# First stage: normalised tiles turned by DMA transposes on SyncE's queue, x loaded from ScalarE's queue, partner rows from GpSimd's

### What is the reference?

```python
x = x + _L0_attn_ref(_layernorm(x, axis=-1), Wq, bq, Wk, bk, Wv, bv, Wo, bo)
x = x + _L0_ffn_ref(_layernorm(x, axis=-1), qweights, scales, biases,
                    lora_a, lora_b, ln_gamma, ln_beta)
# attention
q = (x @ Wq.T + bq).reshape(b, l, H, HD).transpose(0, 2, 1, 3)   # k, v alike
q = _apply_rope(q, cos, sin); k = _apply_rope(k, cos, sin)
attn = softmax(einsum('bhsd,bhed->bhse', q, k) / sqrt(HD))
out = einsum('bhse,bhed->bhsd', attn, v)   ...   return out @ Wo.T + bo
# _layernorm(x) = (x - m) / sqrt(v + eps)
```

### What was edited?

The normalised tile xn is turned by one DMA transpose per tile, from SyncE's queue, straight into XT. The transposes on PE, ScalarE's copies out of PSUM and the PSUM tile ps_t are gone. The loads of x are issued by ScalarE: eight ahead of its loop, and each later one right after the tile that held its buffer is normalised. The small constants come first in SyncE's queue. The first six groups of partner rows are fetched by GpSimd's queue, with semaphores of their own, ahead of GpSimd's squares. ScalarE writes xn again when the DMA transpose of four tiles before has landed, and a K projection waits for the DMA transposes of its four tiles. The program of PE no longer holds anything between the projections that waits for a later tile.

```diff
@@ -325,7 +325,10 @@
 
             def rope_a(v, p, kind, g, r):
                 c0 = (r % 2) * 1024
-                v.wait_ge(sw_ld[r % 2], 64 * (r // 2 + 1))
+                if r < 6:
+                    v.wait_ge(swg_ld[r % 2], 64 * (r // 2 + 1))
+                else:
+                    v.wait_ge(sw_ld[r % 2], 64 * (r // 2 - 2))
                 v.tensor_tensor(swb[:, c0:c0 + 1024], swb[:, c0:c0 + 1024],
                                 ropS[:, g * 1024:g * 1024 + 1024], ALU.mult)
                 v.tensor_tensor(rope_dst(p, kind, g), raw[:, c0:c0 + 1024],
@@ -411,15 +414,11 @@
-                ps_t = e1.enter_context(nc.psum_tensor("ps_t", [128, 1024], F32))
                 ps_y = e1.enter_context(nc.psum_tensor("ps_y", [128, 1024], F32))
                 ps_b = e1.enter_context(nc.psum_tensor("ps_b", [128, 512], F32))
                 b1 = e1.enter_context(nc.Block())
                 onesf = sqb[:, 0:256].bitcast(F32)
 
-                def tbank(g):
-                    return ps_t[:, (g % 2) * 512:(g % 2) * 512 + 512].bitcast(BF16)
-
                 def ybank(u):
 
                     tile = ps_x if u % 4 < 2 else ps_y
@@ -432,26 +431,34 @@
...
+                def x_load(e, g):
+                    e.dma_start(xt[:, (g % NX) * 1024:(g % NX) * 1024 + 1024],
+                                x_in[g * 128:(g + 1) * 128, :]).then_inc(x_ld[g % NX], 16)
+
                 def p1_sy(sy):
+                    sy.dma_start(mats[:], mats_in).then_inc(c_cols, 16)
+                    sy.dma_start(identf[:], identf_in).then_inc(c_cols, 16)
+                    sy.dma_start(cols[:], cols_in).then_inc(c_cols, 16)
                     for g in range(32):
-                        if g == 2:
-                            sy.dma_start(mats[:], mats_in).then_inc(c_cols, 16)
-                            sy.dma_start(identf[:], identf_in).then_inc(c_cols, 16)
-                            sy.dma_start(cols[:], cols_in).then_inc(c_cols, 16)
-                        if g == 12:
+
+                        sy.wait_ge(x_nrm, g + 1)
+                        sy.dma_start_transpose(
+                            XT3[:, :, g * 128:(g + 1) * 128],
+                            xn[:, (g % 4) * 1024:(g % 4) * 1024 + 1024]
+                            ).then_inc(x_t[g % 4], 16)
+                        if g == 6:
                             sy.dma_start(ropC, ropeC).then_inc(c_rope, 16)
                             sy.dma_start(ropS, ropeS).then_inc(c_rope, 16)
-                        if g >= NX:
-                            sy.wait_ge(x_nrm, g - NX + 1)
-                        sy.dma_start(xt[:, (g % NX) * 1024:(g % NX) * 1024 + 1024],
-                                     x_in[g * 128:(g + 1) * 128, :]).then_inc(x_ld[g % NX], 16)
-
-                        for r in {24: (0, 1), 31: (2, 3)}.get(g, ()):
-                            swap_dma(sy, r)
-                    swap_dma(sy, 4)
-                    swap_dma(sy, 5)
                     sy.wait_ge(c_rope, 32)
                     sy.wait_ge(c_cols, 48)
+
+                def swap_g(g_, r):
+                    if r >= 2:
+                        g_.wait_ge(rope_done, r - 1)
+                    c0 = (r % 2) * 1024
+                    for (a, b) in ((0, 32), (32, 0), (64, 96), (96, 64)):
+                        g_.dma_start(swb[a:a + 32, c0:c0 + 1024],
+                                     raw[b:b + 32, c0:c0 + 1024]).then_inc(swg_ld[r % 2], 16)
 
                 def p1_gp(g_):
                     g_.dma_start(wqk[:, 0:2048], wqk_in[0]).then_inc(wqk_ld[0], 16)
@@ -459,11 +466,14 @@
                     for r in range(5):
 
                         g_.wait_ge(raw_done, r + 1)
+                        swap_g(g_, r)
                         if r >= 2:
                             g_.wait_ge(nm_done, r - 1)
                         c0 = (r % 2) * 1024
                         g_.tensor_tensor(sqb[:, c0:c0 + 1024], raw[:, c0:c0 + 1024],
                                          raw[:, c0:c0 + 1024], ALU.mult).then_inc(sqg_done, 1)
+                    g_.wait_ge(raw_done, 6)
+                    swap_g(g_, 5)
                     g_.dma_start(wqk[:, 2048:4096], wqk_in[1]).then_inc(wqk_ld[1], 16)
                     g_.dma_start(wvb[:, 2048:4096], wv_in[1]).then_inc(wv_ld[1], 16)
                     g_.wait_ge(wqk_ld[1], 16)
@@ -501,17 +511,6 @@
                     t.wait_ge(c_cols, 48)
                     u = 0
                     for k in range(18):
-                        if k < 16:
-                            for g in (2 * k, 2 * k + 1):
-                                t.wait_ge(x_nrm, g + 1)
-                                if g >= 2:
-                                    t.wait_ge(x_t, g - 1)
-                                for c in range(NCH):
-                                    ins = t.transpose(
-                                        tbank(g)[:, c * 128:(c + 1) * 128],
-                                        xn[:, (g % 4) * 1024 + c * 128:
-                                           (g % 4) * 1024 + (c + 1) * 128], identb)
-                                ins.then_inc(x_tp, 1)
                         if k == 1:
                             t.wait_ge(b1_mm, 1)
                             t.matmul(ps_b[:, 0:24], onesf, cols[:, 72:96],
@@ -530,7 +529,8 @@
                                 norm1(t, arg, u)
                             else:
                                 if kind == "K":
-                                    t.wait_ge(x_t, 4 * (arg + 1))
+                                    for i in range(4):
+                                        t.wait_ge(x_t[i], 16 * (arg + 1))
                                 for m in range(16 if kind == "V" else 8):
                                     proj_mm(t, 0, kind, arg, m, u, ybank(u))
                             u += 1
@@ -545,8 +545,10 @@
                     assert u == NFIRST
 
                 def p1_act(s):
+                    for g in range(NX):
+                        x_load(s, g)
                     s.wait_ge(c_cols, 48)
-                    for k in range(18):
+                    for k in range(17):
                         if k < 16:
                             s.wait_ge(x_mv, k + 1)
                             s.activation(lnv[:, 2 * k:2 * k + 2], mv[:, 4 * k:4 * k + 4].rearrange(
@@ -558,17 +560,15 @@
                             s.wait_ge(x_nb, k)
                             for g in (2 * k - 2, 2 * k - 1):
                                 if g >= 4:
-                                    s.wait_ge(x_tp, g - 3)
+                                    s.wait_ge(x_t[g % 4], 16 * (g // 4))
                                 s.activation(xn[:, (g % 4) * 1024:(g % 4) * 1024 + 1024],
                                              xt[:, (g % NX) * 1024:(g % NX) * 1024 + 1024],
                                              AF.Identity, scale=rs[:, g:g + 1],
                                              bias=nb[:, g:g + 1]).then_inc(x_nrm, 1)
-                        if k >= 2:
-                            for g in (2 * k - 4, 2 * k - 3):
-                                s.wait_ge(x_tp, g + 1)
-                                s.activation(XT3[:, :, g * 128:(g + 1) * 128],
-                                             tbank(g).rearrange("p (c t) -> p c t", c=NCH),
-                                             AF.Identity).then_inc(x_t, 1)
+                            for g in (2 * k - 2, 2 * k - 1):
+                                if g + NX < 32:
+                                    s.wait_ge(x_nrm, g + 1)
+                                    x_load(s, g + NX)
                     bound_bias(s, 0)
 
                 def p1_dve(v):
```

More of the change, by code:

```diff
@@ L163, in build_nc @@
         x_nrm = sem("x_nrm")
-        x_tp = sem("x_tp")
-        x_t = sem("x_t")
+        x_t = sems("x_t", 4)
+        swg_ld = sems("swg_ld", 2)
         aux_full = sem("aux_full")
```

### What did one profiled run look like?

How to read it: one execution, slowest core, us unless ns; L and a number is a source line. 1 busy time by engine, 2 the same in 40 slices (tenths; PEclk the granted TensorE clock), 3 DMA queues, 4 the chain that set the end, 5 groups by cost and what they waited for, 6 DMA issues and landing times. The chain is left out here.

```text
span 1881.3 us, 32754 instructions; the slowest of 8 cores (1863.8 to 1881.3 us)
## 1 busy us (share of the span) xinstructions
PE 1670.4 (89%) x10754; PEld 620.3 (33%) x10754; DVE 892.9 (47%) x1415; ACT 1448.4 (77%) x1490; POOL 267.8 (14%) x221
## 2 busy tenths in 40 slices
PE   2668999999999999999999998579985889999799
PEld 1443233233233223223223322112223335445334
DVE  3653644653553663563454465235572433233533
ACT  4565999999999999999999999668836485685480
POOL 0010000000000000000000000023215206118700
PEclk9888999999999999999999999879995899999999
DMA  8434212312221421321321221693323010113203
GB/s 253 134 94 78 73 37 54 78 48 61 70 66 29 88 60 33 81 52 35 85 57 35 68 66 37 139 268 117 114 103 112 1 46 1 57 57 106 96 27 153
DMA packets 69584, 148.93 MB, mean 79 GB/s; under 512 B 8752, under 2 KB 28592, under 8 KB 68400
## 3 DMA queue, kind: packets, MB, share of 16 engines
q1 hardware_dynamic: 50544, 116.68, 19.5%
q0 software_dynamic: 18880, 30.16, 9.3%
HBM read 122.95 MB, written 33.03 MB: 83 GB/s over the span
## 5 line engine op out<-in xcount | busy, mean ns | idle before, releaser
L889 ACT ACTIVATE pp<-ps_s,biasM 128x1024 bf16<-128x1024 f32 x1024 | 1097.2, 1115 | 125.1 <-PE ps_s L723 100.6
L720 PE MATMUL ps_s<-qb,kb 64*128 64x512 bf16 x1024 | 395.5, 388 | 40.5 <-ACT pp L889 36.1
L723 PE MATMUL ps_s<-qb,kb 64*128 64x512 bf16 x1024 | 397.6, 390 | 0.0
L736 PE MATMUL ps_o<-pp,vb 128*64 128x512 bf16 x1024 | 320.4, 395 | 4.6 <-DVE oraw L913 4.5
L738 PE MATMUL ps_o<-pp,vb 128*64 128x512 bf16 x1024 | 320.5, 395 | 0.0
L1189 POOL DMA_DIRECT2D qc<-qwT_in x96 | 51.2, 534 | 1112.5 <-DVE tS L982 1107.6
L746 PE MATMUL ps_d<-pp,mats 128*32 128x512 bf16 x2048 | 206.2, 393 | 0.0
L720 PEld LDWEIGHTS ps_s<-qb,kb 64*128 64x128 bf16 x1024 | 94.5, 93 | 336.9 <-issue 335.9
L283 PE MATMUL ps_x<-XT,wqk 128*128 128x512 bf16 x712 | 204.4, 393 | 0.7 <-issue 0.7
L1375 PE MATMUL ps_m<-hT,rop 128*128 128x512 bf16 x768 | 188.4, 390 | 0.0
L1404 PE MATMUL ps_m<-wl,yb 128*128 128x512 bf16 x768 | 170.5, 379 | 0.0
(11 more groups left out here) (124 smaller groups left out, 1778.2 us busy)
## 6 DMA issues: line engine op xcount, KB each, us to landing
sc<-sT_in SPq DMA_DIRECT2D x96, 256.0 KB
xt<-x_in SPq DMA_DIRECT2D x32, 512.0 KB, 5.1
swb<-raw SPq DMA_DIRECT2D x192, 64.0 KB, 2.0
qc<-qwT_in POOLq DMA_DIRECT2D x96, 128.0 KB, 4.3
w_bf<-wout SPq DMA_DIRECT2D x48, 256.0 KB, 4.6
XT<-x_in SPq DMA_DIRECT2D x16, 512.0 KB, 11.3
x2scr<-XT SPq DMA_DIRECT2D x16, 512.0 KB, 2.7
xr<-x2scr POOLq DMA_DIRECT2D x16, 512.0 KB, 3.6
```

The costliest lines, as they stand in the source:

```text
L720: t.matmul(ps_s[:, o0:o0 + 512], kb[0:64, k0:k0 + 128], qb_[0:64, q0:q0 + 512], start=True, stop=True, tile_position=(0, 0))
L723: t.matmul(ps_s[:, o0 + 512:o0 + 1024], kb[64:128, k0:k0 + 128], qb_[64:128, q0:q0 + 512], start=True, stop=True, tile_position=(64, 0)).t ...
L736: t.matmul(ps_o[0:64, :], vb[:, v0:v0 + 64], pp[:, b0:b0 + 512], start=(kt == 0), stop=(kt == 31), tile_position=(0, 0))
L889: s.activation(pp[:, (j % NPB) * 1024:(j % NPB) * 1024 + 1024], ps_s[:, (j % 2) * 1024:(j % 2) * 1024 + 1024], AF.Exp, bias=biasM[:, p % 2 ...
```

### How long did it take before?

| what | value |
|---|---|
| time, median of 2 runs | 1914.72 us (1885.65 and 1943.8) |
| profiled execution, its own time | 1882.85 us |
| span of the profiled core (core 3) | 1881.3 us |
| busy: PE, ACT, DVE, POOL | 1670.4 (89%), 1448.4 (77%), 892.9 (47%), 267.8 (14%) us |
| PE busy in the stretches 0 to 160 us, by 20 us | 0.00, 5.85, 13.74, 16.61, 9.68, 14.54, 10.33, 14.67 us |
| DVE busy in the same stretches | 4.86, 12.69, 9.37, 8.61, 13.64, 13.58, 10.10, 10.40 us |
| DMA busy share in the same stretches | 0.89, 0.93, 0.59, 0.50, 0.44, 0.35, 0.29, 0.13 |
| DMA, x tile (512 KB): issue to landing | median 5.1 us, 32 loads |
| first projection matmul, first attention matmul | 44.76 us, 158.34 us |

### What did the forecast say?

The first stage, about 158 us, was taken as bounded by a loop between in-order programs, then by DMA. Start 20, DVE work 90 and tail 20 us end it near 130 us: from 1885 to 1857 us, range 1832 to 1945.

### What happened to the run time?

The kernel needs nearly the same time, 0.46% more.

The changed kernel is 0.5% slower: medians 1897.53 us against 1888.60 us, ratio 1.0046 with a 95% interval of 1.0025 to 1.0066. In some executions of either kernel some cores run at a lower clock, so the ratio is taken from the others, and because the profiled execution of the changed kernel was such a one (core 5, 1915.7 us), its lines are read mostly from core 0 (1882.5 us), whose first stage lies at the mean of the eight cores.

A forecast was written before the change was run, and what follows sets the result against it.

The forecast's parts named there:

- a loop between in-order programs: First stage: PE waits 42.3 us for ACT's copies, ACT 46.3 us for DVE's statistics, behind projections PE holds; the change opens it.
- A transpose costs about 2.5 us, 80 us in all: First stage: 32 added DMA transposes of 256 KB, estimated by bytes from the x load, 512 KB in 5.1 us.
- DMA contention: First stage: transposes and loads together stretch DVE's remaining work from about 76 us to about 90 us; end near 130 us.
- The start of the tiles: First stage: the tiles were forecast to start at about 20 us.
- the tail to the bias: End of the first stage: from last normalised tile to end of the bias, about 20 us, forecast to stay.
- the DMA side as the new bound: First stage: DMA engines already busy some 82 us; with 80 us of transposes they fill much of it and bound it.
- The way to the other side: First stage: transposes one by one at 5.1 us, 203 us before attention, about 1930 us; slower by over 2% had 0.30.
- The wait for partner rows: First stage: DVE's 13.2 us of waits for rows that shared the queue of x should shorten.

### Why was the prediction wrong?

The forecast was 1857 us, a gain of 1.5%, from a first stage of 130 us instead of 158. The kernel became 0.5% slower, and the stage did not get shorter: the attention starts at 163.3 us in the mean of the cores, where it started at 156.4. The time lay inside the range of 1832 to 1945 us, on the other side of no change.

The main cause is that the DMA transposes, beside the loads of x, fill the DMA engines. Up to the attention the packets took 82.7 us of the 16 engines' time before and 162.3 us after, in a stage of 163.3 us; from 20 to 140 us their busy share is 1.03 to 1.23 on core 0. The run that shows it is the changed kernel with seven eighths of the loads of x left out from the ninth tile on: with all 32 transposes unchanged, the attention started at 128.5 us and the ratio to the kernel before was 0.9872. Whether the stage waits for the rate of the full engines or for the later landing of each transpose (9.9 us, and 4.4 us in that run, on core 0) was not separated.

Step by step:

- *The first stage is bounded by a loop between in-order programs, which the change opens*: right, but it shows only where the DMA engines have room. VectorE's wait for TensorE's projections, 25.4 us before, was still 19.4 us in the changed kernel, where TensorE waits for transposes instead of copies, and 6.5 us with the loads of x cut (core 3). The stage then came down to 128.5 us, near the forecast 130, which is luck in part, as that run leaves out 11 of the 16.8 MB of x. ScalarE's wait for statistics is no measure of the loop: it was 46.3 us before, 22.2 us after and 36.9 us with the loads cut.
- *A transpose costs about 2.5 us, 80 us in all*: the sum came out, in part by luck. The DMA time rose by 79.6 us, which is 2.5 us for each of 32, but that holds what the packets of transposes and loads lengthen each other by. By the packets of their own queue the transposes took 2.3 us each, and 1.7 us with the loads of x cut.
- *DMA contention stretches the remaining 76 us of work to about 90 us, so the stage ends near 130 us*: this is the step that failed. In the mean of the cores 119.5 us passed from the first normalised tile to the last, where 90 us were forecast; it was 114.3 us before. The start of the tiles (22 us against 20) and the tail to the bias (17 us against 20) came as forecast. The prediction named the DMA side as the new bound, with 82 us of DMA work in the stage and 80 us added, which makes 162 us, and yet put the end at 130 us. By that sum the DMA engines would have needed a share of 1.25 over the whole stage; 0.99 was measured. That 163.3 us came so close to 162 is partly chance, as DMA time is no exact floor: on core 3 it was 1.06 of the stretch, and the other runs lie further off (with plain copies in place of the transposes, 123.9 us of DMA time and the attention at 145.0 us; with the loads of x cut, 100.3 us and 128.5 us). The Trainium skill, "DMA: Bandwidth & Descriptors", section "Issuing engines are not separate DMA queues", says that DMAs started by different engines run on the same 16 DMA engines and interleave. The trace agrees: with the loads of x moved to ScalarE's queue beside the transposes on SyncE's, a load landed after 10.7 us (core 0); with the same queues but TensorE turning the tiles it landed after 5.1 us.
- *The way to the other side is a transpose as long as a whole load of x, 5.1 us, one after another*: the landing times came out longer still (9.9 us), but the transposes overlapped (32 times 9.9 us would be 317 us), and more room for that delay brought nothing. With eight buffers of normalised tiles instead of four, ScalarE no longer waited for transposes, and the attention started at 170.8 us, later still.
- *The wait for partner rows should get shorter*: it did with the queues moved and TensorE turning the tiles, from 13.2 us to 2.7 us on core 3. With the DMA transposes it did not: 25.3 us on that core, and 11.0 us on core 0 (12.0 before). On GpSimd's queue the rows were no longer behind the loads of x, but on full DMA engines they landed after 7.4 us instead of 2.5 (core 0).
- A term that was missing: GpSimd now issues the next pair's weight loads behind the last partner rows, at 151 us instead of 132 us (core 0), and the stage cannot close until they have landed. With TensorE turning the tiles and only the queues moved, this alone made the kernel 0.33% slower: the bias came at 155.8 us as before, the attention at 162.7 us. With these loads put first as well, the ratio was 0.9990. In the changed kernel the wait is 3.9 us longer than before, but it could not be won back: with the loads put first the bias came 6.5 us later (165.3 us against 158.8), and the ratio was 1.0080. Why it grew is open.

So the gain forecast from the opened loop, 28 us, was lost to the full DMA engines, and most of the small loss on top (3.9 of the 6.9 us of later start) is the wait at the end of the stage. Why the cores differ so much in the changed kernel (151.9 to 179.6 us, where they lay within 4.4 us) was not tried; the slowest core sets the time.

### What carries over to other kernels?

When work moves from engines to the DMA, add its DMA time to the DMA time that the stage already has, and do not forecast a stage much shorter than the sum; a half-idle DMA (share 0.52 here) is no room if the moved work doubles it and the stage is meant to shrink. The sum is an estimate and no exact floor, since packets overlap and lengthen each other. A change of queues moves the loads that stand behind in them: look for what the end of the stage waits for in each queue. And a wait that is removed while the DMA engines are full can come back elsewhere: here the two waits that were removed from the changed kernel gained nothing.

### What did the runs show of the hardware?

- Beside the loads of x, a DMA transpose of a 128x1024 bf16 tile took 2.3 us of all 16 DMA engines' time and a plain copy of the same tile to the same 256-byte rows 1.3 us, each by the packets of its own queue; with the loads of x cut, a transpose took 1.7 us. The Trainium skill, "Advanced Engine Details and Errata", section "X-Bar Transpose (TRN2)", says that on trn2 transposing DMAs are as fast as regular ones; here the measurement differs, and it decides.
- Packets take longer beside those of another queue: the same 34512 packets of SyncE's queue took 80.6 us of the 16 engines' time beside the full loads of x and 61.2 us beside the cut ones.
- SyncE needed at least 1.23 us, in the median 2.73 us, to issue one transpose, and 0.60 us in the median for the plain copy (core 0). The 2.73 us is no fixed price: with the loads of x cut the median was 1.36 us, and the same 32 transposes stood in a stage that was 34.8 us shorter.
- Taking a wait away from the changed kernel did not make it faster: with eight buffers the ratio was 1.0113 (1.0086 to 1.0140), with the weight loads first 1.0080 (1.0064 to 1.0097), against 1.0046 (1.0025 to 1.0066). The first is clearly slower; the interval of the second just touches. The cause stays open.
